# Turning the experts' weights by a list of rounds in the first stage of a decoder kernel

### What is the reference?

```python
x = x + xattn_L0(layernorm(x), ctx_512, Wq, Wkv, Wout)        # 16 heads of 32, causal softmax
h = layernorm(x)
w = sigmoid(h @ Wg.T); idx = top_k(w + bias, 2)               # router, two of eight experts
h1 = einsum('th,efh->tef', h, W1)                             # W1, W3: 8 x 256 x 512
h3 = einsum('th,efh->tef', h, W3)
x = x + einsum('tef,ehf->th', silu(h1) * h3 * expert_w, W2)   # W2: 8 x 512 x 256
x = x + xattn_L1(layernorm(x), ctx_512, ctx_512)
x = x + ffn_L1(layernorm(x), gate_w, down_w)                  # ternary weights, 8-bit activations
```

### What does the change do?

The rounds in which the tiles are turned come from a list, i = 4, 5, 6 and 9 to 21, in place of i = 7 to 22. The load of a tile stays one round ahead of its turn, and `free` finds the users of the banks by the list. The order of the steps within a round is the same.

```diff
+        TURNS = [4, 5, 6, *range(9, 22)]
+        assert len(TURNS) == B
+
+        def turned_in(i):
+            return TURNS.index(i) if i in TURNS else -1
+
+        def user(kind, age, r):
+            return turned_in(r) if kind[0] == "W" else r - age
+
         def free(eng, bk, kind, b):
             users = banks[bk]
             i = [k for k, _, _ in users].index(kind)
-            r = b + users[i][1]
+            r = TURNS[b] if kind[0] == "W" else b + users[i][1]
             while r >= 0:
                 i -= 1
                 if i < 0:
                     i, r = i + len(users), r - 1
-                if 0 <= r - users[i][1] < B:
-                    eng.wait_ge(users[i][2], r - users[i][1] + 1)
+                n = user(*users[i][:2], r)
+                if 0 <= n < B:
+                    eng.wait_ge(users[i][2], n + 1)
                     return
...
                 run(rows, i - 6)
-                run(load, i - 6)
+                run(load, turned_in(i + 1))
                 run(lows, i - 4)
...
-                go(turn_w, i - 7, 1)
+                run(turn_w, turned_in(i), 1)
...
-                go(turn_w, i - 7, 0)
+                run(turn_w, turned_in(i), 0)
...
-                go(turn_w, i - 7, 2)
+                run(turn_w, turned_in(i), 2)
...
-                run(w_in, i - 7, 1)
+                run(w_in, turned_in(i), 1)
...
-                run(w_in, i - 7, 0)
+                run(w_in, turned_in(i), 0)
...
-                run(w_in, i - 7, 2)
+                run(w_in, turned_in(i), 2)
```

### Where does the old version spend its time?

The page is one execution under the profiler, slowest core; times in us unless marked ns, Lnnn a source line. Parts: engine busy times, 40 slices in busy tenths (PEclk is TensorE's granted clock), DMA queues, the critical chain, the costliest instruction groups (busy, mean ns, idle before and its releaser), DMA issues. The chain is left out here.

```text
span 928.2 us, 16572 instructions
## 1 busy us (share of the span) xinstructions
PE 830.4 (89%) x5314; PEld 451.5 (49%) x5314; DVE 580.6 (63%) x1338; ACT 470.1 (51%) x721; POOL 342.0 (37%) x517
## 2 busy tenths in 40 slices
PE   6899999999997539999999999568899999999985
PEld 5666676766764314555545554322334444444442
DVE  1378888888876613344343432443799998998882
ACT  4346555565563112223322321433678888887873
POOL 2101322212213211111111110533588888776672
PEclk9999999999998759999999999755999999999998
DMA  9223342443532124444464331441122232110000
GB/s 321 73 83 82 104 107 71 117 93 82 109 91 80 59 69 125 128 121 128 136 179 126 119 106 61 126 67 25 24 36 48 47 53 43 36 25 13 25 23 35
DMA packets 64771, 78.77 MB, mean 85 GB/s; under 512 B 17385, under 2 KB 36457, under 8 KB 64689
## 3 DMA queue, kind: packets, MB, share of 16 engines
q1 hardware_dynamic: 56192, 59.07, 22.3%
q0 software_dynamic: 8496, 18.65, 9.4%
HBM read 58.45 MB, written 18.79 MB: 83 GB/s over the span
## 5 line engine op out<-in xcount | busy, mean ns | idle before, releaser
L1012 PE MATMUL e_H<-W13T,e_xT 128*128 x312 | 142.5, 600 | 0.0
L985 POOL DMA_INDIRECT e_xg<-rows_in,e_ids x39 | 38.5, 986 | 193.6 <-PE e_X L1005 142.9
L1629 DVE TRANSPOSE_TENSOR_REDUCE c_part<-c_S 128x64 f32<-128x2048 f32 x32 | 74.0, 2313 | 35.7 <-PE c_S L1384 35.7
L1089 DVE SCALAR_TENSOR_TENSOR e_g<-e_H,e_ids,e_sg 128x256 f32<-128x256 f32 x39 | 18.9, 483 | 120.7 <-ACT e_sg L1048 120.7
L1012 PEld LDWEIGHTS e_H<-W13T,e_xT 128*128 128x128 f32 x312 | 57.0, 193 | 57.8 <-issue 57.8
L1026 PE MATMUL e_Y<-W2T,e_gT 128*128 x156 | 75.3, 605 | 1.9 <-DVE e_y L1094 1.4
L1048 ACT ACTIVATE e_sg<-e_H 128x256 f32<-128x256 f32 x39 | 15.0, 384 | 112.6 <-PE e_H L1012 112.6
L1533 ACT ACTIVATE c_PT<-c_S 128x2048 f32<-128x2048 f32 x32 | 60.2, 1882 | 11.9 <-PE c_S L1395 11.7
L1333 POOL TENSOR_TENSOR c_hg<-c_h,c_g 128x512 f32<-128x512 f32 (+1 forms) x48 | 62.4, 1299 | 8.6 <-DVE c_h L1695 8.4
L392 POOL TENSOR_SCALAR a_rs<-a_mv 128x1 f32<-128x1 f32 x16 | 3.7, 230 | 167.4 <-DVE a_mv L778 167.4
L547 PE MATMUL a_F<-R 128*128 128x512 f32 x128 | 62.3, 632 | 0.5 <-ACT a_kT L635 0.4
(11 more groups left out here) (240 smaller groups left out, 1784.5 us busy)
## 6 DMA issues: line engine op xcount, KB each, us to landing
a_wn<-in_L_ffn_W SPq DMA_DIRECT2D x48, 256.0 KB
slots_out<-e_y SPq DMA_DIRECT2D x39, 256.0 KB, 3.3
a_absn<-in_L_ffn_gate_w SPq DMA_DIRECT2D x16, 352.0 KB, 4.8
e_wst<-in_L_ffn_gate_w SPq DMA_DIRECT2D x22, 256.0 KB, 3.0
rows_in<-a_xn SPq DMA_DIRECT2D x16, 256.0 KB, 2.0
out<-CTX SPq DMA_DIRECT2D x16, 256.0 KB, 2.0
X<-in_x SPq DMA_DIRECT2D x1, 3584.0 KB, 16.9
a_absn<-in_L_ffn_down_w SPq DMA_DIRECT2D x16, 176.0 KB, 4.9
```

Source lines behind the costliest of these rows:

```text
L1012: last = pe.matmul(HB[1 - p][:], xT[:, 1 - p, c, :], at(W13T, e, c), start=(c == 0), stop=(c == HC - 1))
L1629: dve.tensor_reduce(part[:, b % 2, :, s, :], S[:].rearrange("p (g n q) -> p g n q", g=4, q=SLOT), AX.X, ALU.max, apply_transpose=True).the ...
```

### What were the times without the change?

| | |
|---|---|
| median of three runs | 933.0 us (931.89 to 935.13) |
| the profiled execution | 930.07 us, span 928.2 us |
| TensorE busy | 830.4 us (89%) |
| VectorE busy | 580.6 us (63%) |
| ScalarE busy | 470.1 us (51%) |
| GpSimd busy | 342.0 us (37%) |
| mean granted TensorE clock | 0.943 of full speed |

### What was expected?

TensorE was taken to pace the first stage's full rounds. Gains of 5.8 us (3.3 and 2.5) against costs of 5.4 us left 0.4 us, practically no change: 932.4 us predicted, between 929.0 and 936.0.

### Faster or slower?

About level: a run takes 0.38% more time than it did.

The changed kernel is slower: 939.46 us (median of 20 runs) against 935.77 us for the kernel before in the 20 runs beside it, a ratio of 1.0038 with a 95% interval of 1.0023 to 1.0054, so 3.6 us (2.2 to 5.1). The time of 933.0 us that stands ahead of the change was the median of the first three of those 20 runs. A second measurement gave 1.0044 (1.0013 to 1.0075). The profiled execution took 938.28 us, with a span of 936.5 us and a mean granted clock of 0.938.

A forecast was written before the change was run, and what follows sets the result against it.

The forecast's parts named there:

- The bound: Full rounds of the first stage: TensorE sets the pace, busy 16.46 us of 16.70 us, against 14.47 us of VectorE.
- The gain at i = 7 and 8: Rounds 7 and 8: each loses 2.10 us, a 0.44 us wait returns; 1.66 us each, 3.3 us in all.
- The rival named ahead of time: Rounds 7 and 8: VectorE holds them near 16.5 us, the 3.3 us vanish, about 936 us; slower side's chance 0.20.
- The cost at i = 4: Round 4: warm-up products stay, so turns add 1.9 us, plus perhaps 0.5 us for weights queued behind X.
- At i = 5 and 6: Round 5: one turn fits the 0.91 us mask wait, cost 1.3 us; round 6: 2.1 less 0.44, 1.7 us.
- the forecast's faster case: Round 5: the turn inside the 0.91 us wait may keep the clock up, 1 to 2 us more; faster side's chance 0.27.
- The gain at the end: Round 22: VectorE's 2.50 us idle before the last places, on which the second stage's start hangs, goes; 2.5 us gained.

### Why the forecast of no change was wrong

The forecast was 932.4 us, practically the 933.0 us of three runs of the kernel before (its terms add up to a gain of 0.4 us, so to 932.6 us). Measured were 939.46 us, 3.6 us slower than the 935.77 us of the kernel before in 20 runs. Of the 7.1 us by which the forecast missed, 2.8 us are thus the time before; the rest is in the terms.

The main cause: the tile moved to i = 4 costs that round 3.6 us, and what the move was to bring back at i = 7 and 8 is 0.9 us a round. The stretch from the queries of i = 3 to the projection of i = 9, called the front here, took 83.1 to 84.1 us in three traces of the kernel before and 87.2 to 87.6 us in three of the changed one (the third of each with its last two tiles exchanged). With no tile at i = 4 and one at i = 8 again, the rest of the change kept, it took 84.5 us, and the kernel 0.9971 (0.9949 to 0.9994) of the time before; with the change as it is, in a measurement of its own, the kernel took 1.0038 (1.0023 to 1.0054).

**Two sums failed, the one for the front and the one for the end of the stage.** For the front the forecast had a cost of 5.4 us and a return of 3.3 us, so 2.1 us lost; the means of three traces have 3.8 us lost. For the end, from the projection of i = 20 to the experts' first turn, it had 2.5 us gained; the means have 0.5 us gained, since 1.8 us come in at the end and a wait that the forecast left out takes 1.3 us of them. That is a loss of 3.3 us in place of a gain of 0.4 us.

**The bound was right, but it was applied too widely.** The prediction took TensorE as the pace of the full rounds (16.4 us busy of 16.66 us). That holds while the turns are there. Without them round i = 7 is 15.77 us long with 14.97 us of TensorE and 14.01 us of VectorE, and TensorE waits: 0.44 us for ScalarE's copy of the keys and 0.36 us for VectorE's pass over the scores' maxima.

**The gain at i = 7 and 8 was mis-sized: 1.66 us a round forecast, 0.89 us measured.** The 0.44 us were foreseen. The 0.36 us were not, though the trace of the kernel before had this wait, 0.41 us at i = 6, a round without a turn. And the tile was counted as 2.10 us of durations and wait. From start to start its three turns take 0.53, 0.56 and 0.78 us of the round (starts at 69.77, 75.38 and 79.33 us), 1.87 us, since in the timeline a matmul group starts before the one ahead of it has ended. What follows them in the kernel before:

```profile
70.30 0.39 PE L518 MATMUL a_S<-a_lowrow,onesb 3*128 3x512 bf16 x4
...
75.94 1.17 PE L503 MATMUL a_S<-a_qT,a_kT 32*128 32x128 f32 x32
...
79.88 1.07 PE L528 MATMUL a_N<-R,ones 128*32 128x512 f32 x8
```

1.87 - 0.80 = 1.07 us is most of the way to the 0.89 us. The rival named ahead of time, VectorE holding these rounds at 16.5 us, was right in kind and too strong: it held them by 0.36 us.

**The cost at i = 4 was mis-sized: 2.4 us forecast, 3.6 us measured.** The turns' own 1.9 us were right, the warm-up matmuls stayed and left no room. The wait for the first tile's weights was put at 0.5 us, a guess with no row behind it, and is 1.79 us: the three loads were issued at 16.1 to 18.3 us, behind the large load of X, which VectorE picks up at 25.1 us, and the first turn starts at 29.0 us. In the changed kernel:

```profile
16.12 0.81 SPq L337 DMA_DIRECT2D a_wn<-in_L_ffn_W  x1
...
25.13 0.70 DVE L737 BATCH_NORM_STATS2 a_st<-X 128x6 f32<-128x512 f32 x1 [17.14 <-DMA X<-in_x]
```

With these loads issued ahead of X instead, the wait is gone, X is picked up at 28.6 us, the front takes 85.3 us, and the kernel took 0.9996 (0.9968 to 1.0024) of the time before. The Trainium skill's page "DMA: Bandwidth & Descriptors", in the section "Queues, rings and completion order", says that on each DMA engine the descriptors of a ring are consumed in ring order, though a later one may finish its write before an earlier one. The order of use in the two traces agrees: whichever load was issued first was used first, X at 25.1 us or the weights at 27.8 us.

**At i = 5 and 6 the errors nearly cancel:** 1.3 and 1.7 us forecast, 1.70 and 0.93 us measured. At i = 5 a turn did fit into the wait of 0.91 us, but the forecast's faster case, a clock kept up by it, did not come: the granted clock of the round is 0.90 after and 0.89 before. TensorE still waits 2.13 us for the softmax exponentials there, and the turn behind that wait ran in 1.12 us where a turn takes 0.6 us elsewhere. At i = 6 the wait of 0.41 us for VectorE is filled as well as the 0.44 us.

**The gain at the end was right in its place: 2.5 us forecast, 1.8 us measured** from the projection of i = 21 to the experts' first turn (32.8 us to 31.0 us). VectorE's wait of 2.50 us ahead of the last places is gone.

**What was left out is the last tile's load.** It is still the last, and now stands ahead of the projection at i = 21 in place of the ranks at i = 22. TensorE's wait for weights at i = 21 was 2.31 to 2.95 us in the four traces that turned the last but one there and 3.08 to 5.09 us in the six that turned the last one, and the stretch up to that round's projection became 1.3 us longer in the mean (15.6 to 15.7 us before, 15.6 to 18.3 us after). Taken with the 1.8 us, the move of the last tile was worth 0.5 us in place of 2.5 us. By itself it cost nothing that the times can show: with only the last round's tile moved, to i = 6, the wait at i = 21 was 4.16 us and the kernel took 0.9988 (0.9959 to 1.0017) of the time before.

That there is a wait at all follows from the order of the work: a tile's loads are issued once the tile before it has been turned. In the changed kernel the last ones were issued at 304.89 us, just after the third turn of i = 20 (304.20 us), and TensorE, with few steps left in these rounds, was back at the next turn 1.9 us later, against 6.5 us in a full round (253.79 to 260.34 us).

```profile
304.89 0.33 SPq L337 DMA_DIRECT2D a_wn<-in_L_ffn_W  x1
305.26 1.44 SPq L338 DMA_DIRECT2D a_wn<-in_L_ffn_W  x1
```

Why the last loads land later than the last but one is open; in this trace, the one with 5.09 us, issuing the second of them took 1.44 us, where it mostly took 0.43 us.

What stays open: with two tiles moved from i = 7 and 8 to i = 4 and 5 and the last round's tile left there, the trace shows the front 3.4 us longer, but the times give 1.000 (0.9974 to 1.0027), below the 1.004 that this would make. None of the four edited kernels was measurably slower than the kernel before, and the changed kernel was not timed beside them, so a part that a difference between measurements plays cannot be ruled out. The times of single edits do not add up to the whole; the placing of the loss rests on the traces, which agree on the front within 1 us, and the times of the run without a tile at i = 4 are in keeping with it.

### What carries over to other kernels?

Before work is moved into the fill of a pipeline, look at what its operands wait for there: here the first tile's weights, issued behind the large load of X, were used 3.9 us after it. Work taken out of a round frees only the time to the next bound, so list the short waits that this work hides (a round without it in the same trace has them) and the next engine's busy time, and count it from start to start, not by the sum of durations. And where a late wait is moved, ask what stands behind it in its new round.

### What did the runs show that was not expected?

The same kernel scatters far more from one execution to the next than the change is worth. In three traces of the kernel before (one with its last two tiles exchanged), the stretch from the projection of i = 9 to that of i = 20 took 184.5, 194.3 and 193.0 us. Part of it is waiting on small transfers: TensorE's waits for the row of maxima between 100 and 300 us sum to 2.1 us in the shortest and 7.3 us in each of the others. And a wait can cost twice: behind one of 2.11 us the projection's eight matmuls took 5.40 us instead of 3.70 us. Windows of that kernel, a round without such a wait and the stretch around it:

```profile
225.00:242.00 17.00, 16.64 (x161) 11.57 (x160) 14.31 (x38) 9.79 (x16) 4.44 (x10) 1.00 0.32 94
242.40:251.00 8.60, 6.49 (x26) 2.72 (x29) 3.34 (x21) 4.82 (x4) 0.00 (x0) 0.80 0.32 61
```

The granted clock is 1.00 of full speed in the first and 0.80 in the second. The first two profiles, 928.2 us and 936.5 us, differed by twice what the medians do; a single pair of traces is a guide to places, not to sizes.
